# New order of the words of all engines in an eight-core kernel of four stacked graph layers

## What was changed

All four strings are written anew with the same words. In the setup, TensorE takes keys:2 and scores:1 and 2 ahead of the first squaring, and the squarings stand more evenly among the attention words. VectorE takes add_rows (the sum of the row vectors and two scaled ones) ahead of first_power and no longer behind keep_square:0. The scaled vectors now raise rows_ready to 2 in place of row_step to 1, so that GpSimd's split_rows doesn't wait for add_rows; the counts behind it are one lower. GpSimd's m_skip:0 and 1 stood near the front and m_skip:2 to 7 together between t_spread_inv:3 and t_rstd2:3; now the eight stand at four places, and only 6 and 7 still behind t_spread_inv:3. In the last layer the masks of TensorE, the row maxima t_max and the layer-norm words of VectorE, and the copies of ScalarE come in another order. No word's own operations are changed. The diff, cut to its core:

```diff
@@ -77,103 +77,102 @@
 TENSOR = """
-    first_fill:0 fuse:0 keys:0 fuse:1 values:0 scores:0 keys:1 sum_squares:0 values:1 scores:1 squaring:0 squaring:1
-    keys:2 sum_diagonal:2 turn_probs:0 fuse_layer_1:0 squaring:2 scores:2 squaring:3 mix:0 turn_probs:1 squaring:4
-    keys:3 values:2 mix:1 values:3 scores:3 turn_probs:2 sum_diagonal:5 turn_x:4 squaring:5 mix:2 scores:4 squaring:6
-    turn_x:5 turn_probs:3 values:4 mix:3 squaring:7 scores:5 turn_probs:4 turn_x:6 sum_diagonal:8 values:5 squaring:8
...
     token_products:17 state_products:17 t_turn_h:1 token_products:19 t_spread:0 t_project:0 state_products:19
-    token_products:21 state_products:21 t_turn_x1:0 t_mask:0 t_mask:1 t_mask:2 t_mask:3 t_keys:0 t_queries:0
-    t_turn_h:2 t_scores:0 t_spread:1 t_project:1 t_values:0 t_fill:4 t_mask:4 t_fill:5 t_turn_h:3 t_turn_x1:1 t_mask:5
-    t_mask:6 t_mask:7 t_queries:1 t_spread:2 t_keys:1 t_project:2 t_turn_probs:0 t_values:1 t_turn_probs:1 t_scores:1
-    t_turn_probs:2 t_turn_probs:3 t_turn_inv:0 t_mix:0 t_turn_x1:2 t_fill:8 t_mask:8 t_spread:3 t_queries:2 t_out:0
...
+    first_fill:0 fuse:0 keys:0 fuse:1 scores:0 keys:1 values:0 sum_squares:0 keys:2 scores:1 scores:2 fuse_layer_1:0
+    turn_probs:0 squaring:0 values:1 squaring:1 mix:0 sum_diagonal:2 turn_probs:1 squaring:2 values:2 squaring:3
+    keys:3 squaring:4 mix:1 turn_probs:2 sum_diagonal:5 scores:3 mix:2 squaring:5 turn_x:4 values:3 scores:4
+    squaring:6 turn_probs:3 values:4 squaring:7 turn_x:5 mix:3 sum_diagonal:8 scores:5 squaring:8 turn_x:6
...
+    token_products:21 state_products:21 t_turn_x1:0 t_mask:0 t_mask:2 t_mask:3 t_keys:0 t_queries:0 t_turn_h:2
+    t_mask:1 t_scores:0 t_spread:1 t_project:1 t_values:0 t_fill:4 t_fill:5 t_mask:5 t_turn_x1:1 t_mask:6 t_turn_h:3
+    t_mask:4 t_queries:1 t_spread:2 t_keys:1 t_project:2 t_turn_probs:0 t_turn_probs:1 t_values:1 t_mask:7 t_scores:1
+    t_turn_probs:2 t_turn_probs:3 t_turn_inv:0 t_turn_x1:2 t_mix:0 t_keys:2 t_queries:2 t_out:0 t_fill:8 t_spread:3
...
 SCALAR = """
-    copy_keys:0 copy_values:0 copy_keys:1 exps:0 copy_keys:2 copy_values:1 copy_probT:0 exps:1 copy_probT:1 exps:2
-    copy_keys:3 copy_values:2 copy_values:3 normalise_a:0 copy_probT:2 copy_xT:4 normalise_a:1 exps:3 slopes:4
...
+    copy_keys:0 copy_keys:1 copy_values:0 copy_keys:2 exps:0 copy_probT:0 exps:1 copy_values:1 copy_probT:1 exps:2
+    high_W:0 copy_keys:3 copy_values:2 copy_probT:2 normalise_a:0 copy_xT:4 exps:3 copy_values:3 slopes:4
...
 VECTOR = """
-    idle:0 copy_fused:0 copy_fused:1 symmetric:0 biased:0 row_max:0 norm_square:0 masks:0 first_power:0 keep_square:0
-    add_rows:0 keep_square:1 add_diagonal:2 biased:1 invert_trace:2 row_max:1 invert:0 keep_square:2 copy_fused_1:0
-    biased:2 keep_square:3 row_max:2 residual:0 stats:0 keep_square:4 invert:1 moments:0 add_diagonal:5 residual:1
-    shifts:0 stats:1 normalise_v:0 moments:1 invert_trace:5 biased:3 invert:2 shifts:1 row_max:3 normalise_v:1
...
-    fresh_kept:19 kept_part:19 t_scale:0 hidden:19 t_shift:0 t_skip:0 fresh_kept:21 kept_part:21 hidden:21 t_norm0:1
-    t_res0:2 t_stats0:2 t_max:0 t_max:1 t_max:2 t_max:3 t_moments0:2 t_stats1:1 t_moments1:1 t_scale:1 t_shift:1
-    t_skip:1 t_norm0:2 t_invert:0 t_res0:3 t_stats0:3 t_moments0:3 t_norm0:3 t_stats1:2 t_moments1:2 t_scale:2 t_max:4
-    t_shift:2 t_skip:2 t_max:5 t_weigh:0 t_max:6 t_max:7 t_res2:0 t_stats2:0 t_moments2:0 t_invert:1 t_stats1:3
-    t_moments1:3 t_shift2:0 t_scale:3 t_shift:3 t_skip:3 t_max:8 t_max:9 t_max:10 t_max:11 t_weigh:1 t_x2:0 t_res2:1
...
+    idle:0 copy_fused:0 copy_fused:1 symmetric:0 biased:0 masks:0 row_max:0 norm_square:0 add_rows:0 biased:1
+    first_power:0 row_max:1 keep_square:0 copy_fused_1:0 keep_square:1 invert:0 add_diagonal:2 biased:2 invert_trace:2
+    row_max:2 keep_square:2 residual:0 keep_square:3 stats:0 invert:1 keep_square:4 moments:0 add_diagonal:5
+    residual:1 shifts:0 normalise_v:0 invert_trace:5 biased:3 stats:1 row_max:3 moments:1 invert:2 keep_square:5
...
+    split_low:21 hidden:17 t_stats1:0 t_moments1:0 fresh_kept:19 kept_part:19 t_scale:0 hidden:19 t_shift:0 t_skip:0
+    t_moments0:1 fresh_kept:21 kept_part:21 hidden:21 t_norm0:1 t_res0:2 t_stats0:2 t_max:0 t_max:1 t_moments0:2
+    t_max:2 t_stats1:1 t_moments1:1 t_scale:1 t_shift:1 t_skip:1 t_norm0:2 t_max:3 t_res0:3 t_stats0:3 t_invert:0
+    t_moments0:3 t_stats1:2 t_moments1:2 t_scale:2 t_shift:2 t_skip:2 t_max:4 t_max:5 t_max:6 t_max:7 t_weigh:0
+    t_norm0:3 t_res2:0 t_stats2:0 t_moments2:0 t_shift2:0 t_stats1:3 t_moments1:3 t_scale:3 t_invert:1 t_max:8 t_max:9
+    t_shift:3 t_skip:3 t_weigh:1 t_max:10 t_max:11 t_x2:0 t_res2:1 t_stats2:1 t_moments2:1 t_invert:2 t_shift2:1
...
 GPSIMD = """
     constants:0 causal:0 root:0 split_rows:0 rstd:0 rstd:1 rstd:2 rstd:3 rstd:4 rstd:5 rstd:6 rstd:7 t_rstd0:0
-    m_skip:0 m_skip:1 t_rstd1:0 t_rstd0:1 t_rstd1:1 t_rstd0:2 t_spread_inv:0 t_rstd0:3 t_rstd1:2 t_rstd2:0
-    t_spread_inv:1 t_rstd1:3 t_rstd2:1 t_spread_inv:2 t_rstd2:2 t_spread_inv:3 m_skip:2 m_skip:3 m_skip:4 m_skip:5
-    m_skip:6 m_skip:7 t_rstd2:3 m_rstd3:0 m_rstd3:1 m_rstd3:2 m_rstd3:3 m_rstd4:0 m_rstd3:4 m_rstd3:5 m_rstd4:1
-    m_rstd4:2 m_rstd3:6 m_rstd3:7 m_rstd4:3 m_rstd4:4 m_rstd4:5 m_rstd4:6 m_rstd4:7
+    t_rstd1:0 t_rstd0:1 m_skip:0 t_rstd1:1 t_rstd0:2 t_rstd0:3 t_spread_inv:0 m_skip:1 m_skip:2 t_rstd1:2 t_rstd2:0
+    m_skip:3 m_skip:4 m_skip:5 t_rstd1:3 t_spread_inv:1 t_spread_inv:2 t_rstd2:1 t_rstd2:2 t_spread_inv:3 m_skip:6
+    m_skip:7 t_rstd2:3 m_rstd3:0 m_rstd3:1 m_rstd3:2 m_rstd3:3 m_rstd4:0 m_rstd3:4 m_rstd3:5 m_rstd4:1 m_rstd4:2
+    m_rstd3:6 m_rstd3:7 m_rstd4:3 m_rstd4:4 m_rstd4:5 m_rstd4:6 m_rstd4:7
 """
 
 
@@ -398,16 +397,16 @@
         pool.wait_ge(s["sum_copied"], 1)
         pool.wait_ge(s["rows_loaded"], 32)
         nc.gpsimd.tensor_tensor(t["brow"][:, 3, :], t["brow"][:, 3, :], t["brow"][:, 0, :], ALU.add).then_inc(s["row_step"], 1)
-        pool.wait_ge(s["row_step"], 2)
+        pool.wait_ge(s["row_step"], 1)
         nc.gpsimd.tensor_copy(t["bpart"][:, 0, :, :], t["brow"][:, 1:7, :]).then_inc(s["parts_ready"], 1)
         pool.wait_ge(s["parts_ready"], 1)
         nc.gpsimd.tensor_tensor(t["bres"][:, :, :], t["brow"][:, 1:7, :], t["bpart"][:, 0, :, :], ALU.subtract).then_inc(s["row_step"], 1)
-        pool.wait_ge(s["row_step"], 3)
+        pool.wait_ge(s["row_step"], 2)
         nc.gpsimd.tensor_copy(t["bpart"][:, 1, :, :], t["bres"][:, :, :]).then_inc(s["parts_ready"], 1)
         pool.wait_ge(s["parts_ready"], 2)
         nc.gpsimd.tensor_tensor(t["bres"][:, :, :], t["bres"][:, :, :], t["bpart"][:, 1, :, :], ALU.subtract) \
             .then_inc(s["row_step"], 1)
-        pool.wait_ge(s["row_step"], 4)
+        pool.wait_ge(s["row_step"], 3)
         nc.gpsimd.tensor_copy(t["bpart"][:, 2, :, :], t["bres"][:, :, :]).then_inc(s["parts_ready"], 1)
 
     return dict(constants=constants, causal=causal, root=root, split_rows=split_rows)
@@ -444,7 +443,7 @@
     def fuse_layer_1(_):
 
         pe.wait_ge(s["gat_loaded"], 16)
-        pe.wait_ge(s["row_step"], 1)
+        pe.wait_ge(s["rows_ready"], 2)
         for j in range(2):
             x = nc.tensor.matmul(b_rows[:, j, :], t["W1gT"], t["avec"][:, j, :], start=True, stop=True)
         x.then_inc(s["summed"], 1)
@@ -492,7 +491,7 @@
         vec.tensor_tensor(t["cols"][:, 0:16], t["cols"][:, 0:16], t["cols"][:, 20:36], ALU.add).then_inc(s["rows_ready"], 1)
         for j in range(2):
             x = vec.tensor_scalar(t["avec"][:, j, :], t["ones"][:, :], t["cols"][:, 18 + j:19 + j], None, ALU.mult)
-        x.then_inc(s["row_step"], 1)
+        x.then_inc(s["rows_ready"], 1)
 
     def masks(_):
         dve.wait_ge(s["ident_ready"], 2)
```

More of the change, by code:

```diff
@@ L85 @@
[L85 to L89, removed]
@@ new lines @@
+    turn_probs:4 squaring:9 scores:6 squaring:10 mix:4 values:5 turn_probs:5 sum_diagonal:11 turn_x:7 squaring:11
+    mix:5 squaring:12 scores:7 squaring:13 values:6 sum_diagonal:14 turn_probs:6 squaring:14 values:7 squaring:15
+    mix:6 squaring:16 turn_probs:7 spread_1:0 sum_diagonal:17 spread_1:1 project_1:0 squaring:17 mix:7 spread_2:0
+    project_1:1 squaring:18 project_2:0 spread_2:1 spread_1:2 squaring:19 project_2:1 project_1:2 sum_diagonal:20
+    token_products:0 squaring:20 spread_1:3 squaring:21 token_products:2 project_1:3 spread_2:2 squaring:22 spread_2:3
@@ L91 @@
+    token_products:4 project_2:2 project_2:3 sum_diagonal:23 token_products:6 squaring:23 state_products:6 squaring:24
+    token_products:1 squaring:25 rayleigh_product:0 token_products:3 token_products:8 rayleigh_sums:0
     token_products:10 state_products:10 token_products:5 token_products:12 state_products:12 token_products:7
-    state_products:7 token_products:14 fill_products:9 token_products:9 token_products:16 state_products:16
-    fill_products:11 token_products:11 token_products:18 state_products:11 state_products:18 token_products:13
```

(84 more changed lines are left out.)

18 lines of the change are left out of this document (removed).

## What the kernel has to compute

```python
# x [128,128,128], adj [128,128]
# layer 0: causal attention with adj as an additive mask
q, k, v = split(x @ Wqkv); p = softmax(where(causal, q @ k.T / sqrt(C) + adj, -1e30)); x = LN(x + (p @ v) @ Wo)
# layer 1: graph attention
Wh = x @ W; e = leaky(Wh @ a1 [:, None] + Wh @ a2 [None, :], 0.2); x = LN(x + softmax(where(adj == 0, -inf, e)) @ Wh)
# layer 2: two graph convolutions, then for p = 1..4 the last state of an LSTM over windows of p tokens
h = relu(adj @ (x @ Wg0 + bg0)); h = relu(adj @ (h @ Wg1 + bg1))
for p in 1..4: h[:, p-1::p] = lstm_last(Wih[p-1], Whh[p-1], bih[p-1] + bhh[p-1], windows(h, p))
x = LN(x + h)
# layer 3: graph convolution with a Laplacian scaled by its largest eigenvalue, 4-head attention, MLP
L_norm = 2 * L / eigvalsh(L)[-1] - I
x1 = relu(LN(L_norm @ x @ Wc + bc)) + x
x2 = LN(x1 + masked_attention(x1) @ Wo + bo); m = gelu(x2 @ W1 + b1) @ W2 + b2
x = LN(x + LN(x2 + m))
```

## The kernel as it stood

| what | value |
|---|---|
| time of the slowest core, median | 241.29 us |
| time of the profiled execution | 241.3 us |
| span of that execution's slowest core (core 1), the one that the profile shows | 239.5 us |
| spans of the 8 cores | 236.8 to 239.5 us |
| TensorE busy | 213.1 us (89%) |
| ScalarE busy | 174.8 us (73%) |
| VectorE busy | 172.6 us (72%) |
| GpSimd busy | 49.4 us (21%) |

### One profiled run, no edit

The page is one execution under the profiler, slowest core; times in us unless marked ns, Lnnn a source line. Parts: engine busy times, 40 slices in busy tenths (PEclk is TensorE's granted clock), DMA queues, the critical chain, the costliest instruction groups (busy, mean ns, idle before and its releaser), DMA issues.

```text
span 239.5 us, 4754 instructions; the slowest of 8 cores (236.8 to 239.5 us)
## 1 busy us (share of the span) xinstructions
PE 213.1 (89%) x1467; PEld 167.0 (70%) x1467; DVE 172.6 (72%) x619; ACT 174.8 (73%) x476; POOL 49.4 (21%) x81
## 2 busy tenths in 40 slices
PE   6899999999999989999999997979999897999800
PEld 2769899889885567665888776564868576789700
DVE  0179888799775677566556789799778847259992
ACT  2158798883867397858857835667598999989795
POOL 3046311121100000000000043003304020636462
PEclk9799999999999999999999999999999999999975
DMA  6998000000000000000000000000000000000023
GB/s 123 289 313 254 4 2 3 0 3 3 0 0 3 0 3 3 0 0 0 0 0 3 0 0 4 0 1 3 0 3 1 4 0 0 3 0 3 3 66 110
DMA packets 5322, 7.21 MB, mean 30 GB/s; under 512 B 1201, under 2 KB 3761, under 8 KB 5042
## 3 DMA queue, kind: packets, MB, share of 16 engines
q1 hardware_dynamic: 5008, 6.76, 10.2%
q10 hardware_dynamic: 290, 0.15, 0.2%
HBM read 5.85 MB, written 1.05 MB: 29 GB/s over the span
## 4 chain that ended last, share of the span: by engine, by line
PE 61%; ACT 18%; DVE 11%; issue 6%; DMA 2%; POOL 0%; POOLq 0%; ACTq 0%; SPq 0%; DVEq 0%
PE bank L1068 8%; ACT raw L1319 6%; PE bank L1043 4%; ACT gate L1085 3%; PE bank L666 3%; PE bank L702 3%; PE bank L1021 3%; PE bank L540 3%; PE bank L1023 3%; PE bank L1022 3%; ACT raw L1310 3%; DMA x<-in_xT_dram 2%; PE bank L675 2%; DVE mlp_st L292 2%; PE bank L1198 2%
## 5 line engine op out<-in xcount | busy, mean ns | idle before, releaser
L1085 ACT ACTIVATE gate<-bank,cols 128x512 f32<-128x512 f32 (+2 forms) x78 | 40.7, 563 | 13.6 <-PE bank L1068 11.0
L1476 POOL TENSOR_TENSOR tr_rstd<-tr_mv,half 128x4 f32<-128x4 f32 x12 | 12.2, 1023 | 130.9 <-DVE tr_mv L300 130.9
L1068 PE MATMUL bank<-state,raw 128*128 128x256 f32 (+2 forms) x96 | 28.3, 439 | 0.2
L1021 PE MATMUL bank<-token_high,W_high 128*128 128x256 f32 (+2 forms) x60 | 22.2, 370 | 1.8 <-ACT gate L1085 1.8
L1319 ACT ACTIVATE raw<-bank,tr_top 128x128 f32<-128x128 f32 x64 | 22.7, 411 | 0.0
L1068 PEld LDWEIGHTS bank<-state,raw 128*128 128x128 f32 x96 | 17.6, 190 | 6.9 <-issue 2.9
L1023 PE MATMUL bank<-token_low,W_high 128*128 128x256 f32 (+2 forms) x60 | 19.7, 328 | 0.0
L1022 PE MATMUL bank<-token_high,W_low 128*128 128x256 f32 (+2 forms) x60 | 19.6, 327 | 0.0
L1319 ACT ACTIVATION_READ_ACCUMULATOR raw<-bank,tr_top 128x1 f32 x64 | 16.1, 252 | 0.0
L1099 ACT ACTIVATE gate<-cell 128x512 f32<-128x512 f32 (+2 forms) x22 | 11.1, 510 | 6.0 <-DVE cell L1131 4.3
L832 POOL TENSOR_TENSOR rstd<-mv,half 128x4 f32<-128x4 f32 x8 | 8.2, 1026 | 30.7 <-DVE mv L300 26.6
(11 more groups left out here) (223 smaller groups left out, 571.4 us busy)
## 6 DMA issues: line engine op xcount, KB each, us to landing
raw<-in_lstm_dram SPq DMA_DIRECT2D x2, 1024.0 KB, 10.3
x<-in_xT_dram SPq DMA_DIRECT2D x4, 256.0 KB, 5.5
X<-in_x_dram SPq DMA_DIRECT2D x4, 256.0 KB, 5.5
out_dram<-x SPq DMA_DIRECT2D x8, 128.0 KB, 1.8
Wlate<-in_late_dram SPq DMA_DIRECT2D x1, 704.0 KB, 13.4
rep<-in_affine_dram SPq DMA_DIRECT2D x1, 384.0 KB, 14.1
Wfuse<-in_fuse_dram SPq DMA_DIRECT2D x2, 128.0 KB, 3.4
bg<-bpart SPq DMA_DIRECT2D x9, 0.5 KB, 1.7
```

Of the source, the lines that this page charges most:

```text
L1021: nc.tensor.matmul(bank(t, k, b, g), t["W_high"][:, q, g, :], high, start=True, stop=False)
L1068: nc.tensor.matmul(bank(t, k, b, g), t["raw"][:, 1, q * GATES + g, :], view(L["state"], k, b), start=False, stop=True) \
L1085: nc.scalar.activation(view(L["gate"][g], k, b), bank(t, k, b, g), ACT.Tanh if g == G else ACT.Sigmoid, bias=t["cols"][:, q * GATES + g:q ...
L1476: nc.gpsimd.tensor_tensor(rs[:, :], mv[:, 0, :, 1], t["half"][:, :], ALU.pow).then_inc(s["norms"][n]["rstd_ready"], 1)
```

## Measured

The kernel now needs 1.3% less time.

The changed kernel takes 236.65 us (236.44 to 237.72) beside 240.65 us before; the ratio is 0.987, with a 95% interval of 0.985 to 0.989. That is 1.3% or 3.1 us faster, outside the forecast range (237.8 to 243.0 us) and three times the forecast gain. One execution before took 269.13 us and is left out of the ratio but not of the median (the middle of the other three is 240.01 us), which is why the ratio gives 3.1 us where the two medians differ by 4.0 us.

The account below looks back on a forecast made before the run. The change can win only where a pace-setting engine idles: TensorE nearly all of 12 to 220 us, ScalarE from 190 to 205 us. Terms -0.5 - 0.7 - 0.1 = -1.3 us, 0.3 taken back: 241.3 - 1.0 = 240.3 us, range 237.8 to 243.0.

Parts of the forecast that it names:

- The setup and attention stage: 12 to 40 us: TensorE idles 1.0 us in all; spreading the squarings among the attention work was to win 0.5 us.
- The cells: LSTM cells: the sum held no term for them ahead of the transition at 125 to 150 us.
- the hand-over to the last layer: LSTM cells to last layer, 125 to 150 us: of TensorE's 2.0 us idle, a new order may cut perhaps 0.7 us.
- The last layer: Spreading six skip terms (GpSimd, 4.15 us at 207.25 us) wins about 0.1 us; no TensorE or VectorE gain from 190 to 205 us.
- The feared opposite: Last layer: exponentials wait for interleaved row maxima, ScalarE loses some 0.6 us in each of four groups, about 243.5 us; no own chance.
- The end of the MLP: The MLP's end runs on short dependent steps; left at zero, give or take 0.5 us.
- An engine on which nobody waits: GpSimd at the skip terms, 207.25 us: VectorE idles behind ScalarE's copies, so freeing GpSimd is worth about 0.1 us.
- The 0.3 us taken back for new waits: Whole kernel: about 0.3 us of the gain deducted for new waits that a fixed order of some thousand instructions makes.
- The base: The time of the kernel before from which the forecast subtracted its gain: 241.3 us.

## Afterwards

### Why the prediction was wrong

**The outcome and its cause.** The kernel became 1.3% faster (236.65 beside 240.65 us, ratio 0.985 to 0.989), where 0.4% was forecast. The gain is mostly TensorE's time in the first two thirds. Taking stages of the new order one by one shows three parts that add up: with the new order up to 60 us alone the kernel won 1.3 us (238.34 beside 239.64 us), with the LSTM cells' order added 2.5 us (237.22 beside 239.75 us), and with the last layer's too 3.1 us (by the ratio, and by the median end of the last layer norm on the eight cores). So 1.3 us comes from the setup and the attention layers, 1.2 us from the cells, 0.55 us from the last layer. The step that failed is the size of each of these terms: they were put at 0.5 us, nothing and 0.1 us.

**The setup and attention stage was forecast at 0.5 us and measured 1.3 us.** The prediction counted TensorE's idle time between 12 and 40 us, 1.0 us, as all that could be won, and gave the new order half of it. With the new order up to 60 us alone, 0.7 us of this idle time went (1.00 to 0.31 us, medians of the cores), and 0.3 us more between 40 and 52 us (0.32 to 0 us), which hadn't been counted. The remaining 0.3 us is in no idle time. A busy column counts an instruction that nobody overlaps at its full length: a squaring between other products takes 0.22 us in the chain of waits; one whose successor waits for it takes 0.50 us, and 0.87 us to the start of the next squaring, of which the idle column holds only 0.38 us. That the 0.3 us are such squarings fits this but isn't shown one by one. "TensorE: Matmul & The Clock Gate" in the Trainium skill, section "Step-by-step: what each phase is for", says that the drain of one matmul overlaps the fill of the next in a stream, which an isolated one can't do. This case's rows agree, with 0.22 us in a stream and 0.50 us alone. Which of the moved words in this stage wins how much wasn't tried apart.

**The cells were forecast at nothing ahead of 125 us, and the hand-over to the last layer at 0.7 us.** The reverse was measured. The cells' order won 1.2 us, about 0.6 us of it as idle time between 80 and 128 us and some 0.25 us as idle time from there to 153 us. The prediction had no term for the first of these, though the core that it read shows room there, 0.91 us idle from 80 to 100 us:
```profile
80.00:100.00 20.00, 19.09 (x77) 13.02 (x76) 14.78 (x36) 16.09 (x29) 0.00 (x0) 1.00 0.00 2
```
In the 25 us of the hand-over TensorE's idle time was 2.10 us before and 1.93 us after (medians of the cores). The kernel with the cells' old order under the new last layer lost 0.9 us at the hand-over, because VectorE took a token's low part early whose high part the old order of ScalarE delivered late (a wait of 0.89 us): the strings of two engines belong together.

**The last layer was forecast at 0.1 us and won 0.55 us.** ScalarE is still busy 14.71 of 15.00 us between 190 and 205 us. The feared opposite, exponentials that wait for the row maxima, is not there: the lead grows from 2.8 us at the first exponential to 3.2 us at the last. (Its price was also added up a little wrong: four times 0.6 us on 241.3 us is 243.7 us, not 243.5.) Which of the moved words there wins the 0.55 us wasn't tried apart. The end of the MLP, put at zero, is right: the lead is 3.15 us at the last exponential and 3.10 us at the last layer norm.

**"An engine on which nobody waits" was right for the final kernel and wrong as a reason.** With GpSimd's old order put back in the new kernel the time is the same (237.19 us; 0.54 us won behind the cells in place of 0.52). But GpSimd's new order alone in the old kernel made it slower, 243.79 beside 239.64 us: 1.6 us of that is TensorE waiting for a spread inverse behind three skip terms (2.11 us) and a power (1.02 us).

**The 0.3 us taken back for new waits** wasn't seen in the sum: the parts add up without it. There is a new wait on some cores, though, which the last section shows.

**The base was too high.** The 241.3 us came from an execution whose slowest core, at 239.5 us, was 2 us above the others. That core waited for its first transfer (busy 2.35 us from 4 to 8 us, another core 3.42), and its clock was then at the lower of its two levels, 1.2 GHz, for most of 3 us (granted 0.52 of full speed from 8 to 11 us, 1.00 on the other). Later executions of the same kernel had medians of 239.64, 239.75 and 240.83 us on three chips. From 239.7 us and with the right gain of 3.1 us the forecast would have been 236.6 us. So of the 3.65 us between forecast and measured time 2.1 us is the gain, and the rest the base.

**The new counts are no bookkeeping.** The prediction took the semaphore change for neutral. In three kernels that had the new counts and the old early order, TensorE's sequence fell 1.1 to 1.2 us behind within the first 20 us, since VectorE's scaled vectors (1.86 in place of 0.48 us) ran into GpSimd's subtraction. With the sum of the rows and these vectors moved forward in the old order they took 0.47 us again on the cores whose transfer came in time. The change has this move too: the vectors end at 12.4 us on the core where the subtraction begins at 13.7 us.

### What to carry to other kernels

When TensorE looks 97% busy, the idle column is no upper bound of what an order can win, and one core's column, read in part, is less than that. Look in the chain of waits for one operation at two lengths (0.50 and 0.22 us here), and count each long one as room. Nor is idle time always to be had: the 2 us at the hand-over hardly moved. Judge a stage by the last instruction behind which both kernels have done the same words, on the medians of all cores; the first instruction that moved shows a lead which is partly only a change of places (2.0 us shown, 1.3 us real). Before a wait between VectorE and GpSimd is dropped, see what will then run side by side. And try an order as a whole: GpSimd's new order alone made the old kernel 2.7 us slower, and the new last layer alone 1.5 us (medians of the cores), 1.1 us of each from the new counts.
